# Asking for the first expert group's rows and splitting the first expert's weights at the end of the stage before, in a mixture-of-experts kernel

### What is the reference?

```python
x = x + ga * rwkv6_time_mix(modulated_layernorm(x))          # first stage
x = x + gb * lilora_ffn(modulated_layernorm(x))              # second stage
x = x + ga1 * test_time_training(modulated_layernorm(x))     # second stage, delta rule
# routing (second stage) and experts (third stage), CF = 1.2, K = 2, E = 8, F = 1024
probs = jax.nn.softmax(xt @ Wg + bg, axis=-1)
gate_vals, exp_idx = jax.lax.top_k(probs, K)
gate_vals = gate_vals / jnp.sum(gate_vals, axis=-1, keepdims=True)
pos = place of each entry in its expert's queue;  keep = pos < capacity
h = jax.nn.gelu(buf @ W1[e] + b1[e], approximate=True)
ye = h @ W2[e] + b2[e]
out[token] += gate * ye[e, pos]                               # for kept entries
x = x + gb1 * out
```

### What was edited?

- At the end of its second stage, GpSimd clears the two result buffers, waits for `get` and for all entries to have landed, asks for the first group's entries, waits for the normed rows to be stored and for the entries to have landed, and asks for the first group's rows. This was the start of the third stage.
- ScalarE and VectorE split the first expert's first weights at the end of the second stage; the third stage does it for the other seven.
- The entries of a batch that ends in tile 23 or later are sent two tiles a turn, so those of tiles 16 to 31.
- The buffers of rows and results now lie in the space of `x_stream`, whose tiles have been consumed by then; the split weights and `who` are allocated ahead of the second stage.

```diff
+def name_rows(pool, m, r, n):
+    for i in range(2):
+        pool.indirect_dma_start(
+            out=m.who[n % HELD][:, i, :], out_offset=None, in_=r.lists[:, :],
+            in_offset=bass.IndirectOffsetOnAxis(ap=m.get[:, 2 * n + i:2 * n + i + 1], axis=0))\
+            .then_inc(m.who_in[n % HELD], 16)
...
+def fetch_rows(pool, m, r, n):
+    pool.wait_ge(m.who_in[n % HELD], 32 * (n // HELD + 1))
+    for i in range(2):
+        pool.indirect_dma_start(
+            out=m.rows[n % HELD][:, i, :], out_offset=None, in_=r.rows[:, :],
+            in_offset=bass.IndirectOffsetOnAxis(ap=token_of(m, n, i), axis=0)).then_inc(m.rows_in[n % HELD], 16)
...
+            def per_turn(last):
+                return 2 if last >= TILES - 9 else 1
+
             def send(t, slot, turn):
...
                 for u in range(t + 1):
                     _, first, last = batch_of[u]
-                    if last + u - first == t:
+                    if last + (u - first) // per_turn(last) == t:
                         send_tile(u)
...
+            pool.wait_ge(*HP("xb", TILES - 1))
+            for s in range(2):
+                pool.memset(m.res[s], 0.0).then_inc(m.emptied, 1)
+            pool.wait_ge(*CD("get", 0))
+            pool.wait_ge(m.put_done, 16 * TILES * TOPK)
+            name_rows(pool, m, r, 0)
+            pool.wait_ge(m.rows_done, 16 * TILES * BATCH)
+            fetch_rows(pool, m, r, 0)
...
+            for i in range(2):
+                dve.wait_ge(*m.W1A(f"upper{i}", 0))
+                dve.tensor_tensor(half_of(m.w1s[1], i), half_of(m.w1, i), half_of(m.w1s[0], i), ALU.subtract)\
+                   .then_inc(m.W1D[f"lower{i}"], 1)
+
             dve.wait_ge(*CE("gb", 0))
...
+            act.wait_ge(m.w1_in, 32)
+            act.wait_ge(*HP("xb", TILES - 1))
+            for i in range(2):
+                act.activation(half_of(m.w1s[0], i), half_of(m.w1, i), ACT.Copy).then_inc(m.W1A[f"upper{i}"], 1)
...
         @block.gpsimd
         def _(pool):
-            for s in range(2):
-                pool.memset(res[s][:, :, :], 0.0).then_inc(emptied, 1)
-            pool.wait_ge(m.put_done, 16 * TILES * TOPK)
-            pool.wait_ge(m.rows_done, 16 * TILES * BATCH)
...
-            for n in range(AHEAD):
+            for n in range(1, AHEAD):
                 name(n)
-                if n:
+                if n > 1:
                     fetch(n - 1)
...
             def split_w1(n, slot, turn):
                 yield 6
-                if slot % GROUPS == 0:
+                if slot % GROUPS == 0 and n:
```

More of the change, by code:

```diff
@@ L39 @@
 FT = HIDDEN // P
+HELD, AHEAD = 6, 4
 LN_EPS, HEAD_EPS = 1e-5, 0.00064
@@ L222, in alloc_mix, with alloc_turn, sem, token_of @@
     m.dmask = sb("dmask", [P, 2, KH * STEPS])
+def alloc_turn(nc, ctx, m):
+    def sem(name):
+        return ctx.enter_context(nc.semaphore(name))
+    at = HELD * 2
+    m.rows = [m.x[:, 2 * s:2 * s + 2, :] for s in range(HELD)]
+    m.res = [m.x[:, at + 2 * s:at + 2 * s + 2, :] for s in range(2)]
+    m.w1s = [ctx.enter_context(nc.sbuf_tensor(f"d_w1_{part}", [P, KH, HIDDEN], FP32R))
+             for part in ("upper", "lower")]
+    m.who = [ctx.enter_context(nc.sbuf_tensor(f"d_who{s}", [P, 2, ENTRY], FP32)) for s in range(HELD)]
+    m.who_in = [sem(f"d_who_in{s}") for s in range(HELD)]
+    m.rows_in = [sem(f"d_rows_in{s}") for s in range(HELD)]
+    m.emptied = sem("d_emptied")
+    m.W1A = Steps(sem("w1_act"), "upper0 upper1")
+    m.W1D = Steps(sem("w1_dve"), "lower0 lower1")
+def name_rows(pool, m, r, n):
[4 more added lines that the diff above has]
+            .then_inc(m.who_in[n % HELD], 16)
+def token_of(m, n, i):
+    return m.who[n % HELD][:, i, TOKEN:TOKEN + 1].bitcast(I32)
+def fetch_rows(pool, m, r, n):
[4 more added lines that the diff above has]
+            in_offset=bass.IndirectOffsetOnAxis(ap=token_of(m, n, i), axis=0)).then_inc(m.rows_in[n % HELD], 16)
+def half_of(ap, i):
+    n = ap.shape[1] // 2
+    return ap[:, i * n:(i + 1) * n, :].rearrange("p k c -> p (k c)")
 def load_w1(sp, nc, m, a, e, s):
@@ L1389, in _ @@
                 _, first, last = batch_of[t]
-                if last + t - first >= TILES:
-                    send_tile(t)
+                assert last + (t - first) // per_turn(last) < TILES
+            pool.wait_ge(*HP("xb", TILES - 1))
[6 more added lines that the diff above has]
+            fetch_rows(pool, m, r, 0)
         @block.vector
@@ L1861, in pair @@
             return [sb(f"{name}_{part}", shape, FP32R) for part in ("upper", "lower")]
-        w1 = pair("d_w1", [P, KH, HIDDEN])
+        w1 = m.w1s
         w2 = pair("d_w2", [P, FT, CH])
-        HELD, AHEAD = 6, 4
-        rows = [sb(f"d_rows{s}", [P, 2, CH]) for s in range(HELD)]
-        who = [sb(f"d_who{s}", [P, 2, ENTRY]) for s in range(HELD)]
+        rows, who, res = m.rows, m.who, m.res
         share = sb("d_share", [ROWS, BATCH, 2])
@@ L1874, in experts @@
         hs = [pair(f"d_hid{s}", [P, FT, GROUP]) for s in range(2)]
-        res = [sb(f"d_res{s}", [P, 2, CH]) for s in range(2)]
         PARTS = ((0, 0), (1, 0), (0, 1))
-        who_in = [sem(f"d_who_in{s}") for s in range(HELD)]
-        rows_in = [sem(f"d_rows_in{s}") for s in range(HELD)]
-        added, emptied = sem("d_added"), sem("d_emptied")
+        added, emptied, rows_in = sem("d_added"), m.emptied, m.rows_in
         passed = {e: sem(f"d_passed_{e}") for e in ("dve", "pe", "act")}
@@ L1883, in experts @@
         TE = Steps(sem("turn_pe"), "turned")
-        W1A = Steps(sem("w1_act"), "upper0 upper1")
-        W1D = Steps(sem("w1_dve"), "lower0 lower1")
+        W1A, W1D = m.W1A, m.W1D
         W2A = Steps(sem("w2_act"), "upper0 upper1")
@@ L1903, in comes @@
             return not isinstance(e, int) or e < EXPERTS
-        def halves(ap, i):
-            n = ap.shape[1] // 2
-            return ap[:, i * n:(i + 1) * n, :].rearrange("p k c -> p (k c)")
         @block.gpsimd
         def _(pool):
-            for s in range(2):
-                pool.memset(res[s][:, :, :], 0.0).then_inc(emptied, 1)
-            pool.wait_ge(m.put_done, 16 * TILES * TOPK)
-            pool.wait_ge(m.rows_done, 16 * TILES * BATCH)
             def name(n):
@@ L1919, in name @@
                     pool.wait_ge(added, 32 * (n - HELD + 1))
[L1920 to L1927, removed]
+                name_rows(pool, m, r, n)
             def fetch(n):
-                pool.wait_ge(who_in[n % HELD], 32 * (n // HELD + 1))
                 if n >= HELD:
                     pool.wait_ge(*TE("turned", n - HELD))
[L1933 to L1936, removed]
-            for n in range(AHEAD):
+                fetch_rows(pool, m, r, n)
+            for n in range(1, AHEAD):
                 name(n)
-                if n:
+                if n > 1:
                     fetch(n - 1)
@@ L1951, in _ @@
                     pool.indirect_dma_start(
-                        out=out[:, :], out_offset=bass.IndirectOffsetOnAxis(ap=token(n, i), axis=0),
+                        out=out[:, :], out_offset=bass.IndirectOffsetOnAxis(ap=token_of(m, n, i), axis=0),
                         in_=res[n % 2][:, i, :], in_offset=None, compute_op=ALU.add).then_inc(added, 16)
@@ L1983, in split_w1 @@
                         dve.wait_ge(*W1A(f"upper{i}", e))
-                        dve.tensor_tensor(halves(w1[1], i), halves(m.w1, i), halves(w1[0], i), ALU.subtract)\
+                        dve.tensor_tensor(half_of(w1[1], i), half_of(m.w1, i), half_of(w1[0], i), ALU.subtract)\
                            .then_inc(W1D[f"lower{i}"], 1)
@@ L1992, in split_w2 @@
                         dve.wait_ge(*W2A(f"upper{i}", e))
-                        dve.tensor_tensor(halves(w2[1], i), halves(m.w2, i), halves(w2[0], i), ALU.subtract)\
+                        dve.tensor_tensor(half_of(w2[1], i), half_of(m.w2, i), half_of(w2[0], i), ALU.subtract)\
                            .then_inc(W2D[f"lower{i}"], 1)
@@ L2053, in split_w1 @@
                     for i in range(2):
-                        act.activation(halves(w1[0], i), halves(m.w1, i), ACT.Copy).then_inc(W1A[f"upper{i}"], 1)
+                        act.activation(half_of(w1[0], i), half_of(m.w1, i), ACT.Copy).then_inc(W1A[f"upper{i}"], 1)
             def split_w2(n, slot, turn):
@@ L2063, in split_w2 @@
                     for i in range(2):
-                        act.activation(halves(w2[0], i), halves(m.w2, i), ACT.Copy).then_inc(W2A[f"upper{i}"], 1)
+                        act.activation(half_of(w2[0], i), half_of(m.w2, i), ACT.Copy).then_inc(W2A[f"upper{i}"], 1)
             def gelu(n, slot, turn):
@@ L2146, in program @@
         r.rows = nc.dram_tensor("normed", (TOKENS + SPARE, CH), FP32, kind="Internal").ap()
+        alloc_turn(nc, ctx, m)
         with ExitStack() as for_ffn:
```

### What does the profiler show before the change?

One profiled execution on the slowest core, in us unless ns is written; L12 is line 12 of the kernel. 1 busy time (PEld: TensorE's weight loads), 2 busy tenths in 40 slices (PEclk: granted clock), 3 DMA queues, 4 the chain that ended last, 5 costly groups with the idle time before them and its releaser, 6 DMA issues. The chain is left out here.

```text
span 1452.9 us, 34419 instructions
## 1 busy us (share of the span) xinstructions
PE 1224.0 (84%) x13103; PEld 1101.8 (76%) x13103; DVE 1019.6 (70%) x2722; ACT 615.0 (42%) x1713; POOL 751.8 (52%) x1038
## 2 busy tenths in 40 slices
PE   3888888888885688888888787269999999999995
PEld 2567777777774477777777776269999999999995
DVE  4279999999985578878778775436666766667664
ACT  1224444444431255445455453135454545545451
POOL 0144445444443344466566563635666566575652
PEclk9779999999997699999999998579999999999998
DMA  7400000000002100001111011123433434334332
GB/s 112 154 13 2 3 3 3 3 2 3 3 2 68 26 19 23 23 15 23 23 23 23 16 23 23 29 74 64 87 74 77 103 77 81 70 81 103 48 48 23
DMA packets 77617, 60.67 MB, mean 42 GB/s; under 512 B 37354, under 2 KB 71694, under 8 KB 77454
## 3 DMA queue, kind: packets, MB, share of 16 engines
q1 hardware_dynamic: 55118, 36.93, 10.0%
q0 software_dynamic: 19968, 21.14, 9.2%
q10 hardware_dynamic: 2368, 0.40, 0.2%
HBM read 38.44 MB, written 19.99 MB: 40 GB/s over the span
## 5 line engine op out<-in xcount | busy, mean ns | idle before, releaser
L2082 ACT ACTIVATE d_hid<-banks,expert_b 128x246 f32<-128x246 f32 x320 | 131.4, 463 | 217.2 <-PE banks L2113 212.5
L1951 POOL DMA_INDIRECT out<-d_res,d_who x80 | 129.7, 1621 | 153.3 <-DVE d_res L2039 128.2
L2011 DVE TENSOR_TENSOR d_hid_lower<-d_hid,d_hid_upper 128x492 fp32r<-128x492 f32 x160 | 102.8, 670 | 127.0 <-ACT d_hid_upper L2074 127.0
L2113 PE MATMUL banks<-d_xg_upper,d_w_upper 128*128 128x246 f32 x640 | 180.8, 282 | 8.7 <-DVE d_xg_lower L2002 5.2
L2131 PE MATMUL banks<-d_w_upper,d_hid_upper 128*123 128x256 f32 x640 | 183.2, 286 | 0.0
L2113 PE MATMUL banks<-d_xg_lower,d_w_upper 128*128 128x246 f32 x640 | 180.6, 282 | 0.0
L2131 PE MATMUL banks<-d_w_lower,d_hid_upper 128*123 128x256 f32 x640 | 180.2, 281 | 0.0
L2113 PE MATMUL banks<-d_xg_upper,d_w_lower 128*128 128x246 f32 x640 | 180.1, 281 | 0.0
L2131 PE MATMUL banks<-d_w_upper,d_hid_lower 128*123 128x256 f32 x640 | 179.6, 281 | 0.0
L582 POOL TENSOR_TENSOR a_kq<-a_kq,a_tot 128x128 f32<-128x128 f32 x192 | 86.5, 457 | 127.5 <-PE banks L974 115.3
L2113 PEld LDWEIGHTS banks<-d_xg_upper,d_w_upper 128*128 128x128 f32 x640 | 123.2, 192 | 10.5 <-issue 6.7
(11 more groups left out here) (286 smaller groups left out, 3272.4 us busy)
## 6 DMA issues: line engine op xcount, KB each, us to landing
expert_w<-in_L_ffn_W SPq DMA_DIRECT2D x16, 1024.0 KB, 5.4
x_stream<-in_L_attn_query SPq DMA_DIRECT2D x64, 64.0 KB, 2.3
out<-b_x SPq DMA_DIRECT2D x64, 64.0 KB, 4.7
normed<-y_stream SPq DMA_DIRECT2D x64, 64.0 KB
y_stream<-in_L_wmod SPq DMA_DIRECT2D x1, 1536.0 KB, 6.9
d_who<-lists,get POOLq DMA_INDIRECT x80, 2.7
d_rows<-normed,d_who POOLq DMA_INDIRECT x80, 2.8
out<-d_res,d_who POOLq DMA_INDIRECT x80
```

Of the source, the lines that this page charges most:

```text
L1951: pool.indirect_dma_start(out=out[:, :], out_offset=bass.IndirectOffsetOnAxis(ap=token(n, i), axis=0), in_=res[n % 2][:, i, :], in_offset= ...
L2011: dve.tensor_tensor(hs[slot % 2][1][:, fs, :], hid[:, fs, :], hs[slot % 2][0][:, fs, :], ALU.subtract).then_inc(HD[f"lower{j}"], 1)
L2082: act.activation(hid[:, f, :], m.bank[1 + j][:, (f % 2) * GROUP:(f % 2 + 1) * GROUP], ACT.Gelu_apprx_tanh, bias=m.b1[s][:, f:f + 1]).then_ ...
L2113: last = pe.matmul(m.bank[1 + f // 2][:, (f % 2) * GROUP:(f % 2 + 1) * GROUP], w1[w][:, k, f * P:(f + 1) * P], xg[slot % 2][x][:, k * GROU ...
```

### What were the times without the change?

| | |
|---|---|
| time, median of 3 runs | 1450.41 us (1450.33 to 1450.54) |
| the profiled execution's own time | 1454.7 us |
| its span in the trace | 1452.9 us |
| TensorE busy (matmul) | 1224.0 us, 84% |
| VectorE, ScalarE, GpSimd busy | 70%, 42%, 52% |
| granted TensorE clock, mean | 0.93 |
| transfers asked for by GpSimd (software queue) | 21.14 MB, 9.2% of 16 engines' span |

### What did the forecast say?

The prediction took TensorE's idle gap of over 22 us between second and third stage as the limit: 1450.4 us, less 6.9 for the earlier start, plus 0.3 for slower turns, gives 1443.8 us, range 1441.0 to 1447.2.

### Faster or slower?

Run time stayed within half a per cent, down by 0.33%.

The changed kernel takes 1446.49 us (median of 20 runs, 1441.47 to 1450.46); the kernel before took 1451.07 us in the same comparison (median of 20 runs, 1448.30 to 1456.50). The ratio is 0.9967, with a 95% interval of 0.9956 to 0.9978: by the ratio 4.8 us faster, with 3.2 to 6.4 us in the interval. That is inside the forecast range of 1441.0 to 1447.2 us, near its upper end.

What follows compares the result with a forecast made beforehand.

Steps and rivals of the forecast that it cites:

- That the gap reaches the end: Third stage: TensorE is busy 464.10 of 482.10 us from its first matmul, so nearly every microsecond of earlier start reaches the end.
- The early sends: End of second stage: GpSimd's last entry is asked for at about 926.6 instead of 930.47 us, landing near 932.
- The turns of the second stage: Turns 29 to 31: two more requests take 2.5 us against 2.43 us idle on GpSimd, losing 0.3 us in all.
- The strongest other side: Second stage: GpSimd's requests sit on each turn's loop, four turns lose 2.5 us each, time 1453.5 us; slower had 0.04.
- The boundary: Between second and third stage: GpSimd drains its own transfers once more, 4 to 6 us, third stage starting near 943.6.
- The names without the weight load beside them: First group's name requests, now in the second stage: landing takes 2.7 us instead of 6.58 without expert 1's weight load.
- The first weights' split gives nothing: First expert's weights split (2.00 and 2.43 us): already hidden behind the gathers, so moving it gains nothing.

### Why was the prediction right in time and direction, and where its steps were off?

**How near it came.** The forecast was 1443.8 us, a gain of 6.6 us, in a range of 1441.0 to 1447.2 us. Measured were 1446.49 us, inside the range, and a gain of 4.8 us, whose interval of 3.2 to 6.4 us just leaves the 6.6 us out.

**The main cause.** The kernel became 4.8 us faster (ratio 0.9967, 0.9956 to 0.9978) because TensorE's idle gap between the second and the third stage became shorter: from GpSimd's first entry request of turn 29 (below: the mark) to the third stage's first transpose the trace has 109.08 us instead of 114.83 us, 5.75 us less. Two parts of the change carry it. With the entries of the last 16 tiles sent two tiles a turn, and nothing else, that stretch was 111.09 us, 3.74 us less; with the first group's requests and the first weights' split at the stage's end, but one tile a turn, it was 111.80 us, 3.03 us less. Together they give 5.75 us and not 6.77. Two costs that only the whole change has are enough for the missing 1.0 us: the first name request takes 1.74 us instead of 1.01 us beside the split's subtraction, and GpSimd's clears hold up VectorE's list of places, on which the requests wait in the changed kernel. With the clears moved into the third stage that list was ready 5.15 us instead of 6.19 us after the places of the last tile (VectorE's result for which the last entries wait), and the first transpose came 18.69 us instead of 19.74 us after them.

**That the gap reaches the end.** The prediction held that TensorE is busy nearly all the time after its first transpose, so that an earlier start comes out at the end. That held: from its first transpose to the end the third stage took 501.26 us after and 502.19 us before.

**The early sends, 3.9 us.** The prediction had GpSimd's last entry asked for 3.9 us sooner, with two tiles' entries sent in a turn. Right in size. The sends alone gave 3.74 us at the first transpose. The last entry was asked for 91.04 us after the mark (925.50 - 834.46) instead of 94.59 us (930.47 - 835.88), 3.55 us sooner. But the prediction had the names wait for the landing of that entry; in the changed kernel they waited for VectorE's list of places, ready at 929.99, and the first request began at 930.28.

**The turns of the second stage, 0.3 us lost.** The prediction said that two more requests a turn fill an idle stretch of GpSimd's and overrun it by 0.1 us. The mechanism was right, and a loss is not told apart from none: the places of the last tile came 89.34 us after the mark instead of 89.27 us. GpSimd's idle stretch at the head of a turn went from 2.42 and 2.43 us to none in turns 31 and 32, and VectorE's loop did not wait for it measurably. The strongest other side, 2.5 us lost in each of four turns, did not come about.

**The boundary, 4 to 6 us.** The step that failed as a mechanism, and that was priced 1.0 us too low. The prediction called the 5.99 us a drain of GpSimd's own transfers. With GpSimd held in the stage until its rows had landed, the third stage did not start as long after the last request as before, as a drain would have it, but 2.05 us later (7.97 us to the first transpose instead of 5.92 us); about 6 us still passed behind the landing. And it is not a meeting of the engines either: with the early sends alone VectorE ended 3.1 us after GpSimd, and the next stage began 5.55 us after GpSimd. So in these runs it behaves as a fixed price of GpSimd's leaving. In the sum about 4.9 us stood for it (938.7 to 943.6); it was 5.87 us, and that 1.0 us is most of the 1.15 us by which the gap shrank less than the forecast 6.9 us. The prediction took the boundary at 463 us, 0.3 us behind VectorE's last operation, as a sign that the price comes from transfers. It is none: GpSimd had been without work for 6.31 us there, so the same price could pass unseen. What those microseconds are made of, the traces do not show. No kernel here has a boundary that GpSimd leaves without requests and last, so whether the price depends on having asked for transfers at all stays open.

**The names without the weight load beside them, 2.7 us.** Right in size: from the start of the second name request to the row request it took 3.1 us (932.32 to 935.41), where the same step took 6.84 us before (939.88 to 946.72). That the weight load was what stretched it is argued and not shown: the two further name requests that stood beside it before are gone from that place too, and no run takes the load alone away. In the changed kernel the second group's names, with the same load and two further requests beside them, took 4.33 us (945.38 to 949.71). The Trainium skill ("DMA: Bandwidth & Descriptors", section "Anatomy of one DMA — SWDGE (gpsimd) path") gives about 2.0 us as the fixed cost of a transfer that GpSimd asks for, most of it the write receipt; the 2.13 us between the end of the request and the rows' request are near that, and the 3.1 us from its start are above it. The last entries, written to the table in memory, took 4.3 us from request to release with the requests at the stage's end and one tile a turn (929.50 to 933.84).

**The first weights' split gives nothing.** The prediction had the split of the first expert's first weights hidden behind the gathers. Wrong for the changed kernel. It was hidden before, behind the gathers (the first product came at 953.46, long after the split's end), but the change takes those gathers away. With the split put back into the third stage the first product came 113.03 us after the mark instead of 111.80 us: 1.2 us. So moving the split, which by the trace of before would gain nothing alone, is worth 1.2 us at the first product beside the early requests, and that although it delays them: with it put back the first transpose came 0.91 us sooner, of which 0.73 us are the faster first name request. To the end of the span the difference is 0.6 us (610.34 against 610.92 us from the mark).

**What the sum lacked.** The place of the row and result buffers in the space of `x_stream`, which the prediction did not price. With that alone the third stage took 501.23 us instead of 502.19 us, and TensorE's seven waits for rows came to 3.5 us instead of 4.6 us. Why rows arrive sooner there is not settled. The prediction's net 6.6 us therefore meets 5.75 + 0.93 = 6.68 us in the traces, but partly by luck, through a term that it never had: its own terms came out at 5.75 us.

**What stays unsure.** The timed gain is 4.8 us with 3.2 to 6.4 us in the interval, so the trace's 6.68 us lie just outside it, while the 5.75 us lie inside. The times do not separate the parts: the ratio was 0.9973 with the early sends alone, 0.9960 with the requests and the split alone, 0.9952 with the split put back, 0.9953 with the added wait and 0.9934 with the clears moved, so that only the first stands above the changed kernel's 0.9967. They come from other comparisons, with medians of 1455.13 and 1456.14 us for the kernel before, in which the changed kernel was not timed. So the 0.9934 may mean that the clears cost more than the trace's 1.0 us, or only that the comparisons differ; this stays open. The shares of the parts rest on one trace each, in which the last tile's places alone came 89.18 to 90.01 us after the mark. The time from the start to the mark alone differed from 831.93 to 835.88 us among traces of kernels whose work there is the same, so a term of 1 us, as that of the buffers, of the clears or of the split, rests on the traces' stretches and not on the times.

### What carries over to other kernels?

Where GpSimd leaves a stage last, count its leaving as a fixed price (5.6 to 6.0 us here) from its last request or wait, and shorten what stands ahead of that; a wait added there for safety is paid in full (2.05 us here). Moving the start of one stage into the end of the other changes what hides what: price each part again with the others in place, as the weights' split here, hidden before and worth 1.2 us after. And keep GpSimd's clears and VectorE's large subtractions off the moment in which the other of the two works on the chain that sets the boundary.

### What did the runs show of the hardware that was not expected?

VectorE's minimum over 8 columns took 0.22 us before and 1.49 us where GpSimd's clears of 512 columns ran beside it (1.49 us again with the split put back, 1.48 us with the wait added), and 0.17 us once the clears had moved away, with which the list of places behind it was ready 1.04 us sooner. The Trainium skill ("SBUF — State Buffer", section "Who interferes with whom") says that a tensor_scalar can go into a two-port mode in which VectorE and GpSimd exclude each other for whole instructions; the trace agrees, with 1.27 us added beside 1.00 us of clears.

GpSimd's indirect requests were slowed beside VectorE's subtraction of two operands in SBUF: the first name request took 1.74 us, and 1.01 us with the split put back; an entry request beside that subtraction took 1.80 us, its neighbours 0.97 us. The same section of the Trainium skill says that a VectorE instruction with two inputs in SBUF contends with a GpSimd instruction that reads SBUF, and the trace agrees, as these requests read their places from SBUF. The section also infers that such a subtraction leaves the generation of descriptors alone; the requests, which are GpSimd's time for issuing a transfer, were nevertheless 0.7 to 0.8 us longer. Which part of a request is held up, the traces do not show.

GpSimd's leaving of a stage: 5.99, 5.87 and 5.55 us from the end of its last request to the next stage's first instruction, before, after and with the early sends alone (5.55 us too in the kernel before with the buffers' place changed), and about 6 us behind the landing where GpSimd waits for it.
